# Moving layer-norm statistics and the bias sum into VectorE's first pipeline steps, and splitting a zero fill between GpSimd and ScalarE

**Profile.** The page is one execution under the profiler, slowest core; times in us unless marked ns, Lnnn a source line. Parts: engine busy times, 40 slices in busy tenths (PEclk is TensorE's granted clock), DMA queues, the critical chain, the costliest instruction groups (busy, mean ns, idle before and its releaser), DMA issues.

```text
span 264.3 us, 6213 instructions
## 1 busy us (share of the span) xinstructions
PE 221.1 (84%) x1773; PEld 186.6 (71%) x1774; DVE 177.7 (67%) x689; ACT 161.8 (61%) x610; POOL 145.3 (55%) x180
## 2 busy tenths in 40 slices
PE   7929999999999999999778578969989998996000
PEld 7718788888888888888566467848879987994000
DVE  1784778988888889889994375534545554563086
ACT  2363899888888898888841235644666675664000
POOL 2399000455566655555456547775776776777200
PEclk9986999999999999999955589997999999999655
DMA  7802498222222211501016214433343443311395
GB/s 217 231 0 53 120 368 258 56 80 74 82 82 80 81 45 54 156 23 34 30 50 158 55 54 182 109 104 90 84 121 86 102 117 82 89 50 55 113 380 170
DMA packets 32014, 28.91 MB, mean 109 GB/s; under 512 B 4208, under 2 KB 29424, under 8 KB 31600
## 3 DMA queue, kind: packets, MB, share of 16 engines
q1 hardware_dynamic: 24816, 17.12, 23.6%
q0 software_dynamic: 3728, 8.46, 9.5%
q10 hardware_dynamic: 3440, 2.97, 3.5%
HBM read 17.97 MB, written 10.57 MB: 108 GB/s over the span
## 4 chain that ended last, share of the span: by engine, by line
PE 71%; DVE 14%; DMA 4%; issue 4%; ACT 3%; POOL 1%; DVEq 1%; SPq 1%; POOLq 0%; ACTq 0%
PE s_ps L1109 8%; PE s_ps L1176 7%; PE oT_ps L1187 6%; PE o_ps L1216 6%; PE q_ps L1068 5%; PE k_ps L1068 4%; PE v_ps L1083 4%; PE q_ps L1116 4%; PE k_ps L1116 4%; DVE x L1051 4%; PE s_ps L1138 4%; PE k_ps L1090 3%; PE q_ps L1090 2%; PE v_ps L1121 2%; PE oT_ps L1121 2%
## 5 line engine op out<-in xcount | busy, mean ns | idle before, releaser
L517 POOL DMA_INDIRECT lists<-xrow,slot x48 | 54.5, 1136 | 43.9 <-DVE xrow L745 33.7
L573 POOL DMA_INDIRECT results<-yg,xt x64 | 61.3, 958 | 23.6 <-issue 16.2
L600 ACT ACTIVATE prob<-s_ps,nmax 128x128 f32<-128x128 f32 x128 | 45.4, 372 | 15.1 <-DVE nmax L721 15.1
L614 ACT ACTIVATE yg<-y_sb,xt 128x128 f32<-128x128 f32 x48 | 19.3, 402 | 20.8 <-DVE y_sb L771 20.4
L1109 PE MATMUL s_ps<-w_sb,hidT 128*128 x192 | 29.7, 277 | 1.5 <-ACT hidT L617 1.5
L771 DVE TENSOR_TENSOR y_sb<-s_ps,b_sb 128x128 f32<-128x128 f32 x48 | 14.0, 292 | 22.3 <-PE s_ps L1109 22.1
L717 DVE TENSOR_REDUCE smax<-s_ps 128x4 f32<-128x512 f32 x32 | 22.3, 696 | 9.4 <-PE s_ps L1176 9.4
L600 ACT ACTIVATION_READ_ACCUMULATOR prob<-s_ps,nmax 128x1 f32 x128 | 26.8, 209 | 0.0
L1109 PEld LDWEIGHTS s_ps<-w_sb,hidT 128*128 128x128 f32 x192 | 25.2, 191 | 2.2 <-issue 2.2
L998 DVE TENSOR_TENSOR prob<-prob,rsum 128x512 f32<-128x512 f32 x32 | 23.6, 738 | 1.1
L533 POOL TENSOR_TENSOR rstd<-ve,neg_half 128x1 f32<-128x1 f32 x16 | 9.2, 574 | 21.2 <-DVE ve L970 20.9
(11 more groups left out here) (178 smaller groups left out, 536.4 us busy)
## 6 DMA issues: line engine op xcount, KB each, us to landing
xt<-lists SPq DMA_DIRECT2D x64, 65.0 KB, 1.9
w_sb<-in_L_ffn_W SPq DMA_DIRECT2D x32, 128.0 KB, 2.6
b_sb<-in_L_ffn_b SPq DMA_DIRECT2D x1, 2048.0 KB, 8.3
prod_sb<-results SPq DMA_DIRECT2D x4, 384.0 KB, 6.6
prod_sb<-results ACTq DMA_DIRECT2D x4, 384.0 KB, 7.6
lists<-filling ACTq DMA_DIRECT2D x1, 1040.0 KB, 11.0
b_sb<-in_L_ffn_b SPq DMA_DIRECT2D x1, 1024.0 KB, 12.1
results<-yg,xt POOLq DMA_INDIRECT x64, 2.2
```

The costliest lines, as they stand in the source:

```text
L517: pool.indirect_dma_start(lists, bass.IndirectOffsetOnAxis(ap=slot[b % 2][:, k:k + 1], axis=0), xrow[b % ROWS][:, k, :], None).then_inc(li ...
L573: pool.indirect_dma_start(results, bass.IndirectOffsetOnAxis(ap=xt[j][:, DEST:DEST + 1].bitcast(I32), axis=0), yg[j][:, :], None).then_inc ...
L600: last = nc.scalar.activation(prob[p][:, g, c, :], s_ps[g][:, c, :], ACT.Exp, bias=nmax[p][:, g, c:c + 1], scale=SCALE, accum_out=psum_row ...
```

**Timings so far.**

- median of 3 runs: 266.42 us
- profiled execution: 266.11 us, span 264.3 us
- granted TensorE clock, mean of the span: 0.907
- busy: PE, DVE, ACT, POOL: 84%, 67%, 61%, 55%
- chain that ended last, by engine: PE 71%, DVE 14%, DMA 4%, issue 4%, ACT 3%
- granted clock, first eight slices of 6.6 us, in tenths: 9 9 8 6 9 9 9 9
- product of probabilities and 1/sum on VectorE (L998), mean of 32: 738 ns
- fill with zeros on GpSimd (L509), 128x4128: 3.53 us

**Reference program.**

```python
# x, ctx: (16, 128, 128); 8 heads of 64; 16 experts, top 3
x = x + cross_attention(layernorm(x), ctx, Wq, Wk, Wv, Wo) + bo      # softmax over 128 keys
h = layernorm(x)
g = top3(softmax(h @ gate)); g = g / sum(|g|)
x = x + sum_e g[e] * (relu(h @ W1[e] + b1[e]) @ W2[e] + b2[e])
```

**Change tried.** VectorE runs only the statistics of batches 0 to 3 ahead of the pipeline. Those of the three other groups stand at the ends of its steps 0, 1 and 2, and GpSimd's powers for them in its own steps 0 to 2. The sum of x and bias moves from GpSimd to the ends of VectorE's steps 0 to 3, four batches each. The zero fill of `filling` is written in two halves, by GpSimd right after its first power and by ScalarE after its first copy, ahead of its copy of batch 0's normalised x.

```diff
+    HALF = 16
 # GpSimd
-            for g in range(NG):
+            def rstd1_of(g):
                 pool.wait_ge(ve1_done, g + 1)
                 nc.gpsimd.tensor_tensor(rstd1[:, grp(g)], ve1[:, grp(g)], neg_half[...], ALU.pow).then_inc(rstd1_done, 1)
+            pool.wait_ge(const_ready, 1)
+            rstd1_of(0)
+            nc.gpsimd.memset(filling[:, 0:HALF, 0:DEST], 0.0).then_inc(filling_ready, 1)
+            rstd1_of(1)
...
-            pool.wait_ge(bo_in, 16)
-            for g in range(NG):
-                pool.wait_ge(x_in[g], 16)
-                nc.gpsimd.tensor_tensor(xbo[:, grp(g), :], x_sb[:, grp(g), :],
-                                        bo_sb[:, None, :].to_broadcast([P, STARTS[g + 1] - STARTS[g], D]), ALU.add).then_inc(xbo_ready, 1)
...
-            nc.gpsimd.memset(filling[:, :, 0:DEST], 0.0).then_inc(filling_ready, 1)
 # GpSimd, in step(i, p)
                     if live(i - 1):
                         rstd_of(i - 1)
+                    if i < NG - 2:
+                        rstd1_of(i + 2)
 # ScalarE, before the pipeline
             nc.scalar.copy(xcT[0][:, 1, :], t_ps[:, N:2 * N]).then_inc(c0_ready, 1)
+            act.wait_ge(zeroed, 2)
+            nc.scalar.copy(filling[:, HALF:E + IDLE, 0:DEST], zero[:, :, None].to_broadcast([P, E + IDLE - HALF, DEST])).then_inc(filling_ready, 1)
             act.wait_ge(t_xc, 1)
 # VectorE
+            def add_bias(first, last):
+                dve.wait_ge(bo_in, 16)
+                nc.vector.tensor_tensor(xbo[:, first:last, :], x_sb[:, first:last, :],
+                                        bo_sb[:, None, :].to_broadcast([P, last - first, D]), ALU.add).then_inc(xbo_ready, 1)
             def normalise1(b, p):
+                if b in STARTS[2:]:
+                    dve.wait_ge(rstd1_done, STARTS.index(b) + 1)
...
 # VectorE, in step(i, p)
-                if is_step(i, 1):
-                    dve.wait_ge(xbo_ready, NG)
                 if is_step(i, 2):
-                    dve.wait_ge(rstd1_done, NG)
...
                 if live(i - 1):
+                    if b % GRP == 0:
+                        dve.wait_ge(xbo_ready, b // GRP + 1)
                     nc.vector.tensor_tensor(x1[:, b, :], o_ps[:, P:P + D], xbo[...], ALU.add)
...
                     nc.vector.tensor_scalar(ve2[q][:, :], mv2[q][:, 1:2], LN_EPS, None, ALU.add).then_inc(ve2_done, 1)
+                if i < NG - 2:
+                    stats1(i + 2)
+                if i < B // GRP:
+                    add_bias(i * GRP, (i + 1) * GRP)
 # VectorE, before the pipeline
             normalise1(1, 1)
-            for g in range(2, NG):
-                stats1(g)
             pipeline(step)
```

More of the change, by code:

```diff
@@ L94, in xattn_moe @@
         neg_half = sb("neg_half", [P, GRP])
+        zero = sb("zero", [P, 1])
         bn1 = sb("bn1", [P, B, 6])
@@ L480, in _ @@
             nc.gpsimd.memset(before[:, :], 1.0).then_inc(cast_ready, 1)
+            nc.gpsimd.memset(zero[:, :], 0.0).then_inc(zeroed, 1)
             nc.gpsimd.memset(ones[:, :], 1.0).then_inc(const_ready, 1)
@@ L486, in _ @@
             nc.gpsimd.iota(expert_i[:, :], [[1, E]], base=0, channel_multiplier=0).then_inc(cast_ready, 1)
-            pool.wait_ge(const_ready, 1)
-            for g in range(NG):
+            def rstd1_of(g):
                 pool.wait_ge(ve1_done, g + 1)
                 nc.gpsimd.tensor_tensor(rstd1[:, grp(g)], ve1[:, grp(g)], neg_half[:, 0:STARTS[g + 1] - STARTS[g]], ALU.pow).then_inc(rstd1_done, 1)
+            pool.wait_ge(const_ready, 1)
+            rstd1_of(0)
+            nc.gpsimd.memset(filling[:, 0:HALF, 0:DEST], 0.0).then_inc(filling_ready, 1)
+            rstd1_of(1)
             pool.wait_ge(cast_ready, 2)
@@ L632, in step @@
                 if is_step(i, 3):
-                    act.wait_ge(filling_ready, 2)
+                    act.wait_ge(filling_ready, 3)
                     act.dma_start(lists[SPARE:SPARE + IDLE * P, :].rearrange("(t p) r -> p t r", p=P),
```

**After the run.** Change in run time: -1.5%.

The kernel after takes 262.49 us (median of 4 runs, 261.73 to 262.88) against 266.33 us before on the same chip, 3.84 us less. The ratio on record is 0.9846 with a 95% interval of 0.9816 to 0.9876; the quotient of the two medians is 0.9856. The profiled execution after was the fastest of the four (261.73 us, span 259.9 us), so the traces differ by a little more, 4.4 us of span.

What follows compares the result with a forecast made beforehand. Attention steps were taken as TensorE-bound from about 30 us, VectorE-chained before. Gains of 4.7 and 2.2 us (about 6.9 by batch 2's scores), less 2.2 given back, net 4.7: 266.4 - 4.7 = 261.7 us, range 259.8 to 264.0.

Steps and rivals of the forecast that it cites:

- The queue before the maxima: Step 0, VectorE: batch 0's maxima wait behind three groups of statistics of 1.39 us each; moving these starts them 2.4 us earlier.
- The instructions held up by GpSimd: Step 0: GpSimd's bias sum stretches two VectorE products and the normalisation; about 2.3 us less in these three.
- Clock and zero fill: Less idling keeps TensorE's clock up, and the fill no longer stretches a scaling (1.03 us instead of 0.17): some 2.2 us.
- That less idling keeps the clock up: TensorE idles 4.83 us, then scores take 2.08 us instead of 1.16; less idling should prevent this, within the 2.2 us.
- The price: VectorE's moved work delays TensorE's transpose of the second normalisation: 1.3 us in step 2, 0.7 in 3, 0.2 in 4.
- The two halves in idle time: Both halves of the zero fill, on GpSimd and ScalarE, fall into idle time before 7 us.
- The rest of the way: The net gain of 4.7 us is carried unchanged through the TensorE-bound steps and the expert tiles.
- The slower outcome: Clock falls anyway, 5.6 us of VectorE work in steps 1 to 3 lands whole, products' conflict only moves: 267.0 us.

**Why the prediction was right.**

The forecast was 261.7 us, range 259.8 to 264.0; measured were 262.49 us against 266.33. It was right, with three parts mis-sized or misread: the fill's effect, the split of the price over the steps, and one half of the fill that did meet something.

**The main cause.** Step 0 of the attention pipeline ran behind VectorE, not TensorE: statistics stood ahead of the first maxima, GpSimd's bias sum (and in step 1 its zero fill) held VectorE's instructions up, and TensorE idled 4.83 us and then worked at half clock. Nearly all of it is gone after the change: the idle time is 0.89 us, the granted clock of 19 to 23.8 us rose from 0.50 to 1.00, and the scores of batch 2 come 6.48 us earlier, counted from those of batch 0. Then 2.25 us are given back, since VectorE now does the moved work in steps that have little slack. That leaves 4.23 us in the traces, against 3.84 in the medians. The measured pieces, in us from the start of one batch's scores to another's (0 to 1, 1 to 2, 2 to 4):

| kernel | 0 to 1 | 1 to 2 | 2 to 4 | sum |
|---|---|---|---|---|
| before | 11.57 | 8.56 | 14.93 | 35.06 |
| statistics moved alone | 8.71 | 7.76 | 16.04 | 32.51 |
| bias sum and zero fill moved alone | 9.33 | 8.33 | 14.94 | 32.60 |
| after: all moved | 6.71 | 6.94 | 17.18 | 30.83 |
| after, zero fill back on GpSimd | 9.37 | 8.69 | 16.39 | 34.45 |
| the same, TensorE kept busy in step 0 | 8.56 | 6.94 | 17.16 | 32.66 |
| after, moved work left out | 6.71 | 6.94 | 14.95 | 28.60 |

**The queue before the maxima, 2.4 us forecast.** Right: the first maximum started 1.21 us after its scores began instead of 3.66, that is 2.45 us earlier, as soon as its own scores were there. With the statistics moved alone, and the bias sum and the whole zero fill left on GpSimd, the kernel gained 2.55 us up to the scores of batch 4. That isn't the queue by itself: there the second product also escaped the sum (0.69 us instead of 1.57), and 1.11 us of price are taken off.

**The instructions held up by GpSimd, 2.3 us forecast.** Right: with the bias sum and the zero fill moved alone, batch 1's scores came 2.24 us earlier relative to batch 0's; the products took 0.69 us instead of 1.23 and 1.57, the normalisation 0.34 instead of 1.28 (the prediction's 1.21 is its part of the chain that ended last). Up to those scores only the sum had held VectorE up, since the fill began at 22.14 us; no run moved the sum without the fill. The two savings nearly add up: by batch 2's scores they gave 3.66 and 2.47 us alone, 6.48 together.

**Clock and zero fill, 2.2 us forecast.** The total at batch 2's scores was right (6.9 forecast; 6.78 counted from the start of the traces, 0.30 of it because batch 0's scores began earlier in this execution; 6.48 without that). The 2.2 us for clock and fill together were not measured by themselves: 6.48 less 2.45 for the maxima and 2.24 for the held instructions leaves an estimated 1.8. The prediction also took the fill as a stretch worth 0.86 us, and that reading was wrong. In the trace before, the scaling doesn't run slowly beside the fill, it ends with it:

```profile
22.14 3.53 POOL L509 MEMSET filling<- 128x4128 f32 x1
```
```profile
24.68 1.03 DVE L721 TENSOR_SCALAR nmax<-smax 128x4 f32<-128x4 f32 x1
```

So the loss here was as long as what was left of the fill. Put back alone into the kernel after, where it ran in step 0, the fill held a scaling of 0.17 us for 2.02, which ended 0.03 us after the fill, TensorE idled 2.74 us, its scores of batch 1 took 2.08 us instead of 1.16, and the kernel took 265.59 us, 3.1 more. The Trainium skill, "SBUF — State Buffer", section "Who interferes with whom", says that GpSimd shares a pair of ports with some VectorE instructions and that the later one is blocked completely rather than slowed. The traces agree: in four kernels the held instruction ended within 0.05 us of the fill (25.71 and 25.67 us before; 13.59 and 13.56 with the fill put back; 13.77 and 13.76 with TensorE kept busy besides; 20.79 and 20.76 with the statistics moved alone).

**That less idling keeps the clock up.** Right, and tested: with the fill put back and TensorE given matmuls to do in its idle time, the hold stayed 2.02 us, yet batch 1's scores took 1.16 us instead of 2.08, and those of batch 4 came 1.79 us earlier. So of the 3.62 us that the fill put back cost by batch 4's scores, 1.79 were clock. The Trainium skill, "TensorE: Matmul & The Clock Gate", section "What's actually happening", describes a clock that is either full or half and depends on how busy TensorE was; the rows agree with 1.00 and 0.50, and with 1.16 against 2.08 us for the same matmuls.

**The price, 1.3, 0.7 and 0.2 us forecast in steps 2, 3 and 4, 2.2 in all.** The total was right (2.25; with the moved work left out 2.23 us came back, and the time fell to 259.8 us), the place too: TensorE's transpose of the second normalisation, which stands behind VectorE's maxima. The split was not: the waits were 1.16 and 0.94 us, and in step 4 next to nothing. The forecast names only 0.37 us of slack, from which its 1.3 us do not follow (2.1 less 0.37 is 1.7); before the change VectorE waited 0.37, 0.88 and 0.48 us for the scores of steps 2, 3 and 4. Nor is the price a sum of two: it was 0.01 us with the bias sum and the fill moved alone, 1.11 with the statistics alone, 2.25 with all. It depends on the clock too. With all of it moved but the fill put back, so that TensorE ran step 1 at half clock, the same moved work cost 1.46 us; with TensorE kept busy besides, 2.23. Part of what the full clock wins in step 1 is paid back in steps 2 and 3.

**The two halves in idle time.** The prediction put both halves of the fill into idle time. For ScalarE that was right: its half ended at 5.95 us and its next copy came at 7.34. GpSimd's half did meet something: it held VectorE's first normalisation, 1.83 us instead of 0.35, until 6.22 us. TensorE transposed that only at 7.03, so it cost nothing here.

**The rest of the way.** Unchanged, as forecast: 82.7 us from batch 4's scores to the last and 136.4 to the end in both traces. The traces differ by 4.4 us, the medians by 3.84; the profiled execution was the fastest of four, and what the other three lost was not traced.

**The slower outcome.** The prediction gave 267.0 us for the case that the clock falls all the same, 5.6 us of VectorE work land whole, and the conflict on the products is only moved. That doesn't add up: with 2.4 us saved in the queue alone, 266.4 - 2.4 + 5.6 is 269.6, and the fill-list setup in the 5.6 (three small VectorE instructions, about 0.7 us) stood in step 2 before the change as well. None of it came about: the clock stayed up, the products took 0.69 us, and 2.25 us landed.

**What to carry to other kernels.**

Look for the stretch where the bounding engine isn't yet the bounding engine: here TensorE idled 4.83 us in its first step, and the half clock that followed came on top. Work moved out of it isn't free where it lands: before moving it, compare it with what each later step has in slack ahead of the instruction that others wait for (here 0.37 and 0.88 us in steps 2 and 3, against 2.1 us of moved work in each, and the waits came to 1.16 and 0.94). Such slack is only a first estimate, as the change itself moves it: 0.69 us of sum alone cost 0.01, and the full price came only with TensorE at full clock. A long fill or elementwise instruction on GpSimd belongs where VectorE has nothing on the path: here the fill at the wrong place cost 3.62 us by batch 4's scores, of which 1.79 were the clock that TensorE lost in the wait.

**What the runs showed of the hardware.**

A memset of GpSimd over 128x4128 (3.53 us) held a VectorE scaling of 128x4 elements until it ended, 2.02 us for an instruction of 0.17. The maximum before that scaling ran beside the same fill in its usual 0.69 us. TensorE's granted clock stayed at 1.00 through the waits of 0.89, 1.16 and 0.94 us after the change. It was 0.50 behind those of 2.68 us (statistics moved alone), 2.74 (fill put back) and 4.83 (before). Behind that of 3.34 us (bias sum and fill moved alone) it was still 1.00 from 17.5 to 19.0 us and fell to 0.50 by 19.5. Eleven matmuls without use in the place of the wait of 2.74 us kept it at 1.00. Those two kernels, which differ only in these eleven matmuls, showed granted clocks of 0.92 and 1.00 in the same 40 us of the expert tiles, 50 us behind the last scores, and 137.77 and 134.68 us from those scores to the end. Such differences may be part of the scatter between executions; only one execution of each kernel was traced.
